# State-space scans: convolution taps as diagonal products on TensorE, step inputs on VectorE

**Trace summary.** The page is one execution under the profiler, slowest core; times in us unless marked ns, Lnnn a source line. Parts: engine busy times, 40 slices in busy tenths (PEclk is TensorE's granted clock), DMA queues, the critical chain, the costliest instruction groups (busy, mean ns, idle before and its releaser), DMA issues. The chain is left out here.

```text
span 5671.4 us, 62731 instructions
## 1 busy us (share of the span) xinstructions
PE 4856.4 (86%) x21176; PEld 3191.0 (56%) x21176; DVE 3585.8 (63%) x7051; ACT 2151.6 (38%) x4002; POOL 2356.8 (42%) x1446
## 2 busy tenths in 40 slices
PE   7998899467887878888869876978987999999999
PEld 4555477223333333333324444964446999999998
DVE  3664322368988989898873222118856787787786
ACT  2554111045555555555532222326632222222321
POOL 2442400469999989999960000001211221221221
PEclk8997999589999989999989987989988999999999
DMA  2003133212222212222210001740010000000000
GB/s 70 1 1 103 55 117 113 81 53 69 70 68 68 72 63 70 70 70 70 68 53 0 6 0 65 264 171 0 1 78 2 3 4 3 4 4 3 4 4 4
DMA packets 153631, 287.40 MB, mean 51 GB/s; under 512 B 24473, under 2 KB 135568, under 8 KB 144750
## 3 DMA queue, kind: packets, MB, share of 16 engines
q1 hardware_dynamic: 145758, 264.90, 14.3%
q0 software_dynamic: 6656, 14.04, 0.8%
q10 hardware_dynamic: 912, 4.63, 0.2%
HBM read 252.86 MB, written 33.42 MB: 50 GB/s over the span
## 5 line engine op out<-in xcount | busy, mean ns | idle before, releaser
L1496 PE MATMUL ssm_ps<-ssm_hc,net_ident 128*128 128x452 f32 x2048 | 958.9, 595 | 190.8 <-DVE ssm_hc L1729 108.8
L1659 POOL TENSOR_TENSOR ssm_dBu<-ssm_du,ssm_bc 128x904 f32<-128x904 f32 x512 | 1065.8, 2105 | 14.0 <-DMA ssm_bc<-ssm_rows 11.6
L1585 ACT ACTIVATE ssm_ps<-ssm_step,ssm_decay 128x448 f32<-128x448 f32 x1024 | 647.7, 636 | 666.3 <-DVE ssm_ps L1719 433.9
L1496 PEld LDWEIGHTS ssm_ps<-ssm_hc,net_ident 128*128 128x128 f32 x2048 | 391.9, 204 | 725.5 <-issue 347.7
L3083 POOL TENSOR_TENSOR peer_hot_cols<-peer_hot_cols,peer_codesT 128x512 f32<-128x512 f32 (+1 forms) x240 | 293.6, 1223 | 1119.0 <-DVE peer_hot_cols L3099 1119.0
L1719 DVE TENSOR_TENSOR_SCAN ssm_ps<-ssm_ps,ssm_dBu 128x452 f32<-128x452 f32 x512 | 565.2, 1104 | 128.4 <-ACT ssm_ps L1585 44.4
L1719 DVE TENSOR_TENSOR_SCAN ssm_hs<-ssm_ps,ssm_dBu 128x452 f32<-128x452 f32 x512 | 551.6, 1077 | 62.1 <-ACT ssm_ps L1585 36.4
L1668 POOL TENSOR_TENSOR ssm_hc<-ssm_hs,ssm_bc 128x904 f32<-128x904 f32 x256 | 538.8, 2105 | 75.8 <-DVE ssm_hs L1719 75.7
L3008 PEld LDWEIGHTS peer_ps<-peer_hot_cols,peer_hot_rows 128*128 128x128 f32 x3616 | 435.9, 192 | 29.2 <-DVE peer_hot_rows L3096 28.0
L3008 PE MATMUL peer_ps<-peer_hot_cols,peer_hot_rows 128*128 128x64 f32 x3616 | 428.1, 272 | 23.2 <-DVE peer_hot_rows L3096 23.2
L2993 PE MATMUL peer_ps<-peer_xn,peer_down 128*128 128x226 f32 x2048 | 443.5, 362 | 3.3 <-PEq L73 3.3
(11 more groups left out here) (423 smaller groups left out, 7987.2 us busy)
## 6 DMA issues: line engine op xcount, KB each, us to landing
ssm_bc<-ssm_rows SPq DMA_DIRECT2D x256, 452.0 KB, 3.6
ex_w<-in_l_ffn_w SPq DMA_DIRECT2D x64, 1024.0 KB, 6.7
moe_w_gu<-in_moe_gate_up SPq DMA_DIRECT2D x16, 704.0 KB
slots_in<-rt_zeros SPq DMA_DIRECT2D x17, 640.0 KB, 8.4
moe_rows_in<-slots_in SPq DMA_DIRECT2D x16, 512.0 KB
slots_out<-xp_rows_out SPq DMA_DIRECT2D x16, 512.0 KB
moe_w_dn<-in_moe_down SPq DMA_DIRECT2D x16, 384.0 KB
peer_down<-in_peer_down_t SPq DMA_DIRECT2D x1, 4096.0 KB, 17.6
```

The costliest lines, as they stand in the source:

```text
L1496: nc.tensor.matmul(Y_BANK[j][:, 0:GT], c["ident"][:, :], hc[:, q % 2, j, :], start=False, stop=(n == S - 1))\
L1585: nc.scalar.activation(rows(dA(i % 2))[:, :, lo:lo + N - 1], rows(step[hf.d][:, j, :])[:, :, lo:lo + N - 1], ACT.Exp, scale=decay[hf.d][:, ...
L1659: nc.gpsimd.tensor_tensor(dBu[:, q % 2, j:j + 2, :], du[hf.d][:, j:j + 2, :], bc[:, q % RING, 0:1, :].to_broadcast([P, 2, GT]), ALU.mult). ...
```

**Timings so far.**

- time, median of 3 runs: 5674.67 us (5666.39 to 5679.5)
- profiled execution: time, span: 5673.11 us, 5671.4 us
- mean granted TensorE clock, whole span: 0.923
- busy in 1700 to 1800 us, inside the scans: GpSimd 97.17, VectorE 92.39, TensorE 80.64, ScalarE 55.79 us of 100
- granted clock in that stretch: 0.98
- busy in 1600 to 1700 us: GpSimd 95.45, VectorE 89.05, TensorE 83.11, ScalarE 54.82 us; clock 0.93
- first scans, last scans' products: from 1190 us, to beyond 2835 us

**Reference program.**

```python
def _mamba(x, in_w, conv_w, conv_b, xproj_w, dt_w, dt_b, A_log, D_param, out_w):
    xz = x @ in_w.T
    xh, z = jnp.split(xz, 2, axis=-1)                       # 512 inner channels each
    xp = jnp.pad(xh, ((0, 0), (D_CONV - 1, 0), (0, 0)))     # D_CONV = 4
    xc = conv_b + sum((xp[:, k:k + L, :] * conv_w[:, k] for k in range(D_CONV)))
    xc = jax.nn.silu(xc)
    proj = xc @ xproj_w.T                                   # dt (16), B (16), C (16)
    ...
    delta = jax.nn.softplus(dt @ dt_w.T + dt_b)
    A = -jnp.exp(A_log)
    deltaA = jnp.exp(jnp.einsum('bld,dn->bldn', delta, A))
    deltaBu = jnp.einsum('bld,bln->bldn', delta * xc, Bm)
    # h = dA * h + dBu;  y = sum_n h * c  over 16 states
    y = ys.transpose(1, 0, 2) + xc * D_param
    y = y * jax.nn.silu(z)
    return y @ out_w.T
y_fwd = _mamba(x, f_...)
y_bwd = jnp.flip(_mamba(jnp.flip(x, 1), b_...), 1)
h = h + y_fwd + y_bwd          # x is the layer norm of h
```

**Modification.** For each block of 128 channels the x projection is copied out of PSUM (`raw`), four matmuls with diagonal matrices of the tap weights, on inputs shifted by 0 to 3 tokens, add up in `XZ`, and ScalarE writes the result with its bias straight to `xc`; Silu then works in place. GpSimd builds the diagonals, 16 for each direction: those of the first before the first front, those of the second during it. The step inputs move from GpSimd to VectorE, right behind every second step. The normalised input takes the place of the centred one, which makes room for the diagonals. X, conv and Z keep their pitch of seven slots, with Z one slot later than before.

```diff
-        self.out = out or st.sbuf(f"{name}_out", [P, DK, width])
+        self.out = self.centred if in_place else out or st.sbuf(f"{name}_out", [P, DK, width])
...
-    TAP = [17 + 7 * m for m in range(IB)]
-    Z_MM = [18 + 7 * m for m in range(IB)]
+    X_RAW = [15 + 7 * m for m in range(IB)]
+    CONV_MM = [16 + 7 * m for m in range(IB)]
+    CONV = [18 + 7 * m for m in range(IB)]
+    Z_MM = [19 + 7 * m for m in range(IB)]
...
+        taps = [st.sbuf(f"taps{d}", [P, IB, TAPS, P]) for d in range(2)]
...
+        raw = norm.square[:, 0, :]
...
+        def diagonals(d):
+            for m in range(IB):
+                for t in range(TAPS):
+                    nc.gpsimd.tensor_scalar(taps[d][:, m, t, :], c["ident"][:, :], conv_w[d][:, m, TAPS - 1 - t:TAPS - t], None, ALU.mult)\
+                        .then_inc(s["taps_done"], 1)
...
+                pool.wait_ge(s["w_loaded"], FIRST_LOADS)
+                diagonals(0)
+                pool.wait_ge(s["taps_done"], IB * TAPS)
...
+                        if i in CONV_MM:
+                            m = CONV_MM.index(i)
+                            pe.wait_ge(s["x_raw"], IB * hf.fronts + m + 1)
+                            for t in range(TAPS):
+                                source, out = rows(raw), rows(XZ[:, 0:GT])
+                                source, out = ((source[:, :, 0:N - t], out[:, :, t:N]) if f == 0 else
+                                               (source[:, :, t:N], out[:, :, 0:N - t]))
+                                mm = nc.tensor.matmul(out, taps[f][:, m, t, :], source, start=(t == 0), stop=(t == TAPS - 1))
+                            mm.then_inc(s["conv_mm"], 1)
                         if i in Z_MM:
                             m = Z_MM.index(i)
-                            pe.wait_ge(s["conv_step"], TAPS * (IB * hf.fronts + m + 1))
+                            pe.wait_ge(s["conv_done"], IB * hf.fronts + m + 1)
...
-                        if hf.front and i in TAP:
-                            m = TAP.index(i)
+                        if hf.front and i in X_RAW:
+                            m = X_RAW.index(i)
                             act.wait_ge(s["x_mm"], IB * hf.fronts + m + 1)
-                            nc.scalar.activation(conv[:, m, :], XZ[:, 0:GT], ACT.Identity, bias=conv_b[f][:, m:m + 1],
-                                                 scale=conv_w[f][:, m, TAPS - 1:TAPS]).then_inc(s["conv_step"], 1)
+                            nc.scalar.activation(raw, XZ[:, 0:GT], ACT.Copy).then_inc(s["x_raw"], 1)
+                        if hf.front and i in CONV:
+                            m = CONV.index(i)
+                            act.wait_ge(s["conv_mm"], IB * hf.fronts + m + 1)
+                            nc.scalar.activation(xc[f][:, m, :], XZ[:, 0:GT], ACT.Identity, bias=conv_b[f][:, m:m + 1])\
+                                .then_inc(s["conv_done"], 1)
...
-                                nc.scalar.activation(xc[f][:, m0:m0 + IB // 2, :], conv[:, m0:m0 + IB // 2, :], ACT.Silu)\
+                                nc.scalar.activation(xc[f][:, m0:m0 + IB // 2, :], xc[f][:, m0:m0 + IB // 2, :], ACT.Silu)\
...
-                    def step_input(hf, j):                       # on GpSimd
-                        f = 1 - hf.d
-                        pool.wait_ge(s["step_done"], IB * hf.fronts + j + 2)
-                        pool.wait_ge(s["xc_done"], IB * (hf.fronts + 1))
-                        nc.gpsimd.tensor_tensor(du[f][:, j:j + 2, :], step[f][:, j:j + 2, :], xc[f][:, j:j + 2, :], ALU.mult)\
-                            .then_inc(s["du_done"], 1)
-
+                    if weights_late:
+                        pool.wait_ge(late, LATE_LOADS)
+                        diagonals(1)
+                        pool.wait_ge(s["taps_done"], IB * TAPS)
...
-                            if n == S - 3 and hf.front:
-                                step_input(hf, 0)
                             if n == S - 1:
                                 if hf.after:
                                     input_terms(halves[k + 1], 0, 0)
-                                if hf.front:
-                                    step_input(hf, 2)
...
-                    def tap(hf, m, t):                           # on VectorE
+                    def step_input(hf, j):
                         f = 1 - hf.d
-                        src, dst = rows(XZ[:, 0:GT]), rows(conv[:, m, :])
-                        ...
-                        nc.vector.scalar_tensor_tensor(out=dst, in0=src, scalar=conv_w[f][:, m, TAPS - 1 - t:TAPS - t],
-                                                       in1=dst, op0=ALU.mult, op1=ALU.add).then_inc(s["conv_step"], 1)
+                        dve.wait_ge(s["step_done"], IB * hf.fronts + j + 2)
+                        dve.wait_ge(s["xc_done"], IB * (hf.fronts + 1))
+                        nc.vector.tensor_tensor(du[f][:, j:j + 2, :], step[f][:, j:j + 2, :], xc[f][:, j:j + 2, :], ALU.mult)\
+                            .then_inc(s["du_done"], 1)
...
-                        if i in TAP:
-                            for t in range(1, TAPS):
-                                tap(hf, TAP.index(i), t)
                         if i in STEP:
                             ...
+                            if m % 2:
+                                step_input(hf, m - 1)
```

More of the change, by code:

```diff
@@ L85, with __init__ @@
 class Norm:
-    def __init__(self, st, mean_ps, var_ps, name="ln", width=GT, square=None, out=None):
+    def __init__(self, st, mean_ps, var_ps, name="ln", width=GT, square=None, out=None, in_place=False):
         self.mean_ps, self.var_ps, self.width = mean_ps, var_ps, width
@@ L1376, in mamba @@
         Y_BANK, A_BANK, HS_BANK, XZ = ps[0:4], ps[4:6], ps[6], ps[7]
-        norm = Norm(st, XZ, XZ)
-        conv = st.sbuf("conv", [P, IB, GT])
+        norm = Norm(st, XZ, XZ, in_place=True)
         xc, z, step, du = ([st.sbuf(f"{x}{d}", [P, IB, GT]) for d in range(2)] for x in ("xc", "z", "step", "du"))
@@ L1389, in mamba @@
         names = ("w_loaded", "zeros", "expd", "decay_done", "through_done",
-                 "x_mm", "z_mm", "conv_step", "z_raw", "xc_done", "z_done", "xp_done", "rows_done", "row_sent",
+                 "taps_done", "x_mm", "x_raw", "conv_mm", "conv_done", "z_mm", "z_raw", "xc_done", "z_done", "xp_done", "rows_done", "row_sent",
                  "dt_mm", "mag_done", "ea_done", "sp_done", "step_done", "du_done",
@@ L1613, in beside @@
                             if hf.front:
-                                act.wait_ge(s["conv_step"], TAPS * (IB * hf.fronts + m0 + IB // 2))
-                                nc.scalar.activation(xc[f][:, m0:m0 + IB // 2, :], conv[:, m0:m0 + IB // 2, :], ACT.Silu)\
+                                act.wait_ge(s["conv_done"], IB * hf.fronts + m0 + IB // 2)
+                                nc.scalar.activation(xc[f][:, m0:m0 + IB // 2, :], xc[f][:, m0:m0 + IB // 2, :], ACT.Silu)\
                                     .then_inc(s["xc_done"], IB // 2)
@@ L1730, in output_term @@
                             .then_inc(s["hc_dve"], 1)
-                    def tap(hf, m, t):
+                    def step_input(hf, j):
                         f = 1 - hf.d
-                        src, dst = rows(XZ[:, 0:GT]), rows(conv[:, m, :])
-                        src, dst = ((src[:, :, 0:N - t], dst[:, :, t:N]) if f == 0 else
-                                    (src[:, :, t:N], dst[:, :, 0:N - t]))
-                        dve.wait_ge(s["conv_step"], TAPS * (IB * hf.fronts + m) + t)
-                        nc.vector.scalar_tensor_tensor(out=dst, in0=src, scalar=conv_w[f][:, m, TAPS - 1 - t:TAPS - t],
-                                                       in1=dst, op0=ALU.mult, op1=ALU.add).then_inc(s["conv_step"], 1)
+                        dve.wait_ge(s["step_done"], IB * hf.fronts + j + 2)
+                        dve.wait_ge(s["xc_done"], IB * (hf.fronts + 1))
+                        nc.vector.tensor_tensor(du[f][:, j:j + 2, :], step[f][:, j:j + 2, :], xc[f][:, j:j + 2, :], ALU.mult)\
+                            .then_inc(s["du_done"], 1)
                     def beside(hf, i):
```

**Estimate beforehand.** GpSimd was taken to bound the scan stage; savings less TensorE's give-back left 4 to 5 us a half, 65 us over 15 halves, minus 10 at the start: net 55, so 5618 us, 8 in 10 between 5575 and 5668.

**After the run.** Run time went up by 0.78%.

The change made the kernel slower: 5717.11 us (median of 8 runs, 5712.03 to 5730.66) against 5675.15 us before, ratio 1.0078, 95% interval 1.0067 to 1.0089. That is 42 us more, where 57 us less had been forecast.

The account below looks back on a forecast made before the run.

Parts of the forecast that it names:

- GpSimd's 4.2 us come off the path fully: Scan stage: two step inputs of 2.1 us per half leave GpSimd, the assumed bound, and shorten each half fully.
- Of the 5 us of waits about half could go, as VectorE is ahead when Silu stops it: Scan stage, each half: GpSimd's waits for VectorE's scans shrink by about half, since VectorE sheds 6 us net.
- TensorE falls behind, and ScalarE and the scans follow it: 2 to 3 us given back: Conv slots: TensorE, already 81% busy, needs about 11.3 us where GpSimd needs 10.8; 2 to 3 us lost.
- The 11.3 us for seven slots: Conv slots: seven products plus X, conv and Z make about 11.3 us on TensorE, against 10.8 us for GpSimd.
- The start, 10 us: Before the first half: 16 diagonals and four longer conv chains in a front with nothing beside it, about 10 us.
- The way to end slower: TensorE becomes the bound, half-clock stretches hit conv slots: 111 us a half instead of 109, about 5710 us; slower 0.12.
- The half-clock price of 21 us for 32 records: TensorE's sixteen added products per half, two records each: 21 us or more at half clock, from twelve records in 7.75 us.
- The chance of 0.12: Whole kernel: the chance given to the change making it slower, against 0.80 for faster by over 0.2%.
- 13 us more in each 109: TensorE, each half: 32 added records take about 13 us at full clock, from eight back to back in 3.20 us.

**Why the prediction was wrong.**

The kernel took 5717 us where 5618 us was predicted, 42 us more than before instead of 57 us less. The main cause is the convolution on TensorE: with it there and the step inputs left on GpSimd the kernel took 5718 us, and with the step inputs moved and the convolution left on VectorE it took 5668 us, against 5677 us before in the same series. How it acts is read from the traces. ScalarE makes the decays for VectorE's scans, and in the same order it now waits three times per block of 128 channels for TensorE: for the x product, for the convolution, for the z product. TensorE is full while it does the first two of the four blocks. ScalarE's waits at these steps rose from 30 us to 283 us over the stage, VectorE's waits for decays from 81 to 185.5 us.

The stage has 16 passes of scans, called halves, 15 of them with the next one's input prepared beside them. For these 15 the prediction added up: 4.2 us saved on GpSimd, 2.5 us of waits saved, 2 to 3 us given back to TensorE, and 10 us once at the start. The first term accounts for about 55 us of the 99 us by which it missed, the next two, which were to cancel, for most of the rest.

- **"GpSimd's 4.2 us come off the path fully": wrong, and the first step that failed.** GpSimd was 95% busy, and its busy time was read as the bound. Moving its two step inputs alone to VectorE brought about 8 us (ratio 0.999, 0.9981 to 1.0), not the 63 us of 15 halves. In that run GpSimd waits 2.7 to 3.3 us in 14 of 15 halves for the second step input, which VectorE makes behind its last step size, and a product that meets the first one takes 2.97 instead of 2.10 us: together about 3.6 of the 4.2 us. Where a half ends, the chain of step size, step input and first product of the next half sets the time, not the sum of GpSimd's products. Cut by the 16 states of a half, the move takes about 2 us from the first three states and adds about 2 us to the last five.
- **"Of the 5 us of waits about half could go, as VectorE is ahead when Silu stops it": wrong.** The waits were GpSimd's for VectorE's scans, and 73 of their 76 us in the kernel before stood in the two states at or just behind the Silu steps. In the changed kernel these two states have 83 us of them, and the states with the convolution and the Silu steps took 59.3 us instead of 56.5, although VectorE had lost 8 us of taps there. ScalarE had been held for TensorE before the Silu steps already, 3.7 us at the first copy of x alone.
- **"TensorE falls behind, and ScalarE and the scans follow it: 2 to 3 us given back": the mechanism was right, the size came out wrong.** Together with the 2.5 us of the step before it was to cancel; the measured sum of the two is a loss of 2.8 us a half, and how it divides between them no run shows. The 11.3 us for seven slots, the stretch of one block, came true between the first three of the four x products (11.34 us). But it was set against 10.8 us for GpSimd's products, and the kernel before in fact needed 10.3 and 10.5 us from x product to x product. And only TensorE's lag was counted, not what each of ScalarE's waits does to the decays behind it: 3.7, 2.0, 2.0 and 2.0 us before the copies of x, 1.6 us before three of the convolution writes, 0.8 to 1.4 us before three of the z copies, some 17 us a half.
- **Load and placement.** Two parts were then told apart. With ScalarE's copy of x and its write of the convolution one slot later, the work unchanged, the kernel took 5698 us. With two of the four diagonal products left out it took 5689 us. With both it took 5660 us, below the 5674 us of the kernel before in that series. Moving the steps of the first block alone gave nothing (5721 us), since the wait passed to the next steps.
- **The start, 10 us: about right.** The 16 diagonals took 9.30 us, and from the stage's first memset to the first matmul it was 18.2 us instead of 12.5; the first input preparation, up to the first scan, took 6.0 us longer. That is 11.7 us within the stage.
- **The way to end slower** was named as TensorE becoming the bound, with half-clock stretches in the conv slots and 111 us a half, 5710 us. That came near to what happened: 112.2 us a half. In seven of 15 halves the granted clock fell in the third block, behind 2.47 us without a matmul, and the convolution and Silu states then took 60.3 us instead of 58.6, about 12 of the 44 us that the scans lost (an estimate; no run isolates it). The halves without such a stretch lost 2.2 us there as well. The half-clock price of 21 us for 32 records was too low: its row, twelve in 7.75 us, lies in a stretch with a granted clock of 0.62, while four took 3.13 us at 0.51, which makes 25 us. The chance of 0.12 was low for a stage where TensorE stood at 81% and was to get 13 us more in each 109.

Open: how the 42 us would split without any diagonal product while ScalarE's extra copies stay was not tried, nor a schedule with more than seven slots per block. In the profiled execution of the changed kernel the stage begins some 5 us earlier than in that of the kernel before (first memset at 1095.7 and 1101.0 us); why was not looked into.

**What to carry to other kernels.**

Where several engines pass work round in a loop with two buffers, a busy share of 95% on one of them is not proof that its time is the time; look at each point of the loop for the engine that is waited for last. When a step of the engine that feeds the loop in order must wait for a product of an engine that is full there, the wait delays all that comes after it in its queue, however small its own work is: here one slot more between product and step brought 20 us when all four blocks had it, and nothing when one block had it. Before work is moved to an engine with "20% free", count its load in the very slots where the work lands: here TensorE, 81% busy before, then worked 11.34 of 11.34 us in the first two blocks.

**What the runs showed of the hardware.**

A VectorE product with both operands in SBUF does not run beside GpSimd at full speed. The second step input of a half took 1.10 us, with GpSimd idle beside it, in 14 of 15 halves; the first took 1.73 to 1.78 us in 14 of them, and once 5.86 us: there three GpSimd products ran on, the first of them begun before it, and it ended 0.97 us behind the third. Here VectorE, then GpSimd, of the kernel after:

```profile
1623.65 1.78 DVE L1755 TENSOR_TENSOR ssm_du<-ssm_step,ssm_xc 128x904 f32<-128x904 f32 x1
```

```profile
1620.33 4.14 POOL L1685 TENSOR_TENSOR ssm_dBu<-ssm_du,ssm_bc 128x904 f32<-128x904 f32 x2
1624.44 2.94 POOL L1694 TENSOR_TENSOR ssm_hc<-ssm_hs,ssm_bc 128x904 f32<-128x904 f32 x1
```

GpSimd's products end at 1624.47; VectorE's product ends 0.96 us later, at 1625.43; GpSimd's next, issued at 1624.44, takes 2.94 us instead of 2.10, so it too stood still for those 0.84 us. The Trainium skill's page "SBUF — State Buffer", section "SBUF: two separate sides", says that VectorE operations with two SBUF inputs and GpSimd operations (if these read SBUF) take a shared port pair by an exclusive lock, held for the whole instruction, and that the other one blocks fully. The two rows above agree: first one waits, then the other. VectorE's scans and `hc` products read one operand from PSUM, and their mean durations are the same in both kernels (1.08 to 1.10 and 0.60 us). The cost of the lock is small here, about 0.7 us for VectorE and 0.85 us for GpSimd in a half; it was not isolated by a run.
